# A causal attention with two softmaxes per head: geometric scores as row tiles, maximum items spread evenly, the split of the shift on GpSimd

## The chip, the cores and the metric

The kernel runs on one core of one Trainium2 chip. A core has a matrix engine (TensorE, PE in the rows), VectorE (DVE), ScalarE (ACT), GpSimd (POOL), SyncE (SP), which only starts transfers here, and 16 DMA engines. The metric is the device time of the whole program in microseconds (us), the median of several runs. Nothing is shared with another core.

## The reference

The program is a half-step of a mixture-of-experts layer, an attention, and the same half-step again, on 2048 tokens of 128 channels. The change touches the attention alone:

```
q, k, v = xn @ Wq.T, xn @ Wk.T, xn @ Wv.T        # 8 heads of 16 channels, rotary on q and k
scores   = q k^T * scale,  causal                 # "main"
attn     = softmax(scores);      out = attn @ v
qp, kp   = q[..., :3] . dir, k[..., :3] . dir     # one number per token and head
geo      = qp[:, None] * kp[None, :], causal      # "geometric"
geo_attn = softmax(geo);         geo_out = geo_attn @ v
out      = out + head_scales * (geo_out - out)
```

So each head has two matrices of scores, 2048 x 2048 and causal, and both go through an exponential and a product with v.

## The kernel before

Each fp32 operand of the main scores is split into three bf16 parts, and the six products of parts that matter are stacked, which makes 96 rows of contraction (`qt`, `kt`). Three more rows hold the negative maximum of a query's scores, again in three parts (the shift), against rows of ones; so the exponential needs no bias. The geometric scores have 12 rows per head: 9 products of parts and 3 of the shift. `lay_out` writes the keys of all heads as 96 rows (`gk`). For the queries there are eight copies of 96 rows (`gq`), each with all rows but one head's set to zero; six are made by ScalarE and two by GpSimd at the start of `attend`.

`attend` goes over 4 pairs of heads. A pair has 4 chunks of 512 queries (c = 0 to 3), and chunk c has 4c + 4 key tiles of 128 (j), the last four of which cross the diagonal. One (c, j) is a step: 40 steps in a pair, 160 in all, of which 96 are full (512 queries) and 64 diagonal (512, 384, 256 and 128 queries, each 16 times). A step of one head is a main product (L1108), a geometric product (L1110) and, on the diagonal, two more products that add the mask of 128 columns (L1114). ScalarE then takes the exponential of both kinds of one head at once (L1214), and TensorE multiplies them with v in fp32 (L1154): two heads and two kinds make four products with 32 columns of weights each, which start together in four column strips of the array. An fp32 product runs as two instructions, so a step shows eight.

The shift of a chunk needs the maximum of its scores before its steps begin. This is done in items. An item is a product of 128 queries with up to 512 keys (L1129, with the mask product L1132 on the diagonal) and a maximum over it by VectorE (L1274), through two buffers `max_ps`. There are 80 items in a pair. After the last item of a chunk (a unit), VectorE reduces to the shift (L1260) and splits it into three parts in four small operations (L1262 to L1265); TensorE turns it (L1137, also counted as an item), VectorE copies it (L1282) and SyncE stores it into `qt` (L1250). At the end of a chunk VectorE copies the sums (L1291), TensorE turns them (L1161), and VectorE divides and mixes (`mix`, L1297 to L1304).

Order is written out by hand. In step st TensorE does: scores of step st+1 for head 0, one item, scores for head 1, one item, values of step st, further items. `quota` gives each step of a pair its items: 4 in steps 0 to 2, 3 in 3 to 16, 2 in 17 to 24, 1 in 25 to 38. The first three pairs run as a hardware loop (`Fori`) whose body addresses heads by a register; the fourth is written out after it.

## Time and profile before

| | |
|---|---|
| median of 3 runs | 708.03 us (704.59 to 708.58) |
| the profiled execution, its own time | 709.24 us |
| its span | 707.4 us |
| busy: PE, DVE, ACT, POOL | 544.4, 402.2, 397.8, 135.0 us |
| the attention's products, first exponential to last | 214.0 to 598.6 us of the span |

The profile is of one execution. Busy time of TensorE is the union of its matmuls' modelled durations, which overlap: a matmul is pipelined, so what it costs is the distance from its start to the next start. The granted clock is the share of TensorE's full clock of 2.4 GHz that was granted; 0.5 is 1.2 GHz.

### The profile page before, as it was taken

The numbers are of one execution on the slowest core, as the hardware profiler recorded it, in microseconds if no ns is written. First come the engines' busy times: TensorE is split into PE (matmuls) and PEld (weight loads), VectorE is DVE, ScalarE is ACT, GpSimd is POOL, SyncE is SP. The second block draws the span as 40 slices with busy tenths as digits, with TensorE's granted clock in tenths as the row PEclk, the third lists the DMA queues.
The fourth block names the chain that finished last, engine by engine and source line by source line (L and its number), as shares of the span: only waits on it lengthen the run. The fifth ranks groups of instructions, "written<-read, shape, count | busy, mean of one in ns | idle before, by whom it ended". The sixth has DMA issues, their size and how long they took to land. (4 is left out here: it accounts for less than half of the span.)

```text
span 707.4 us, 12446 instructions
## 1 busy us (share of the span) xinstructions
PE 544.4 (77%) x3848; PEld 282.5 (40%) x3848; DVE 402.2 (57%) x1036; ACT 397.8 (56%) x652; POOL 135.0 (19%) x132
## 2 busy tenths in 40 slices
PE   3269922553259999999999969999999998534993
PEld 3259911232123433243332323332333322434993
DVE  4646627786386775348764248863388410654662
ACT  2136613442274677866678827678756787312662
POOL 0057742663040000000000000000000000004775
PEclk9999965775557999999999979999999999755997
DMA  8423130018970000000000000000000000021320
GB/s 281 145 39 53 40 94 4 1 45 158 219 114 2 2 1 3 1 1 0 0 0 0 0 4 1 1 1 1 2 1 1 1 1 0 1 62 32 53 51 18
DMA packets 28567, 25.39 MB, mean 36 GB/s; under 512 B 4038, under 2 KB 25967, under 8 KB 28515
## 3 DMA queue, kind: packets, MB, share of 16 engines
q1 hardware_dynamic: 25574, 19.52, 11.6%
q0 software_dynamic: 2944, 5.22, 3.5%
q8 instruction: 31, 0.51, 0.3%
q14 instruction: 18, 0.15, 0.1%
HBM read 17.21 MB, written 8.32 MB: 36 GB/s over the span
## 5 line engine op out<-in xcount | busy, mean ns | idle before, releaser
L1214 ACT ACTIVATE prob_a<-score_ps 128x1024 f32<-128x1024 f32 (+3 forms) x320 | 271.4, 894 | 117.6 <-PE score_ps L1114 62.9
L1274 DVE TENSOR_REDUCE part_max<-max_ps 128x1 f32<-128x512 f32 (+3 forms) x304 | 177.5, 610 | 118.2 <-PE max_ps L1132 64.2
L1154 PE MATMUL acc_ps<-prob_a,va 128*32 128x512 f32 (+3 forms) x1280 | 151.8, 546 | 0.0
L1108 PE MATMUL score_ps<-qt,kt 99*128 (+3 forms) x320 | 114.1, 357 | 9.6 <-issue 5.4
L1129 PE MATMUL max_ps<-kt,qt 96*128 (+3 forms) x304 | 108.5, 362 | 13.9 <-PEq L879 10.8
L1110 PE MATMUL score_ps<-gq,gk 96*128 (+3 forms) x320 | 113.0, 353 | 0.0
L1108 PEld LDWEIGHTS score_ps<-qt,kt 99*128 (+1 forms) x320 | 31.3, 98 | 92.1 <-ACT prob_a L1214 49.6
L1129 PEld LDWEIGHTS max_ps<-kt,qt 96*128 (+1 forms) x304 | 29.7, 99 | 89.1 <-DVE part_max L1274 40.3
L1227 POOL COPY va<-v_rows 128x128 f32 (+1 forms) x9 | 3.0, 329 | 303.2 <-PE acc_ps L1154 303.2
L465 POOL DMA_INDIRECT rows_second<-rows_dram_second,gather_index_second x23 | 22.3, 970 | 140.1 <-SPq L427 133.4
L1154 PEld LDWEIGHTS acc_ps<-prob_a,va 128*32 128x32 f32 x1280 | 25.4, 108 | 44.4 <-issue 37.0
L1110 PEld LDWEIGHTS score_ps<-gq,gk 96*128 96x128 bf16 x320 | 31.8, 99 | 12.6 <-issue 1.4
L1114 PE MATMUL score_ps<-cb 128*128 128x128 bf16 x256 | 36.2, 224 | 0.0
L501 ACT ACTIVATE hT_second<-hid_ps_second,w_of_second 128x128 f32<-128x128 f32 x92 | 26.3, 368 | 13.9 <-PE hid_ps_second L526 13.8
L501 ACT ACTIVATE hT_first<-hid_ps_first,w_of_first 128x128 f32<-128x128 f32 x92 | 26.2, 368 | 13.9 <-PE hid_ps_first L526 13.8
L465 POOL DMA_INDIRECT rows_first<-rows_dram_first,gather_index_first x23 | 22.3, 968 | 45.6 <-POOLq L232 38.9
L1291 DVE COPY acc_rows<-acc_ps 128x512 f32<-128x512 f32 x16 | 10.9, 683 | 34.4 <-PE acc_ps L1154 34.4
L1114 PEld LDWEIGHTS score_ps<-cb 128*128 128x128 bf16 x256 | 24.7, 101 | 14.0 <-issue 2.1
L1132 PE MATMUL max_ps<-cb 128*128 128x128 bf16 x118 | 26.6, 226 | 0.0
L526 PE MATMUL hid_ps_second<-xn_col_second,w_of_second 128*128 128x128 f32 x184 | 26.2, 289 | 0.0
L526 PE MATMUL hid_ps_first<-xn_col_first,w_of_first 128*128 128x128 f32 x184 | 26.2, 289 | 0.0
L535 PE MATMUL y_ps_first<-w,hT_first 128*128 x184 | 24.5, 276 | 0.6 <-ACT hT_first L501 0.6
(271 smaller groups left out, 701.2 us busy)
## 6 DMA issues: line engine op xcount, KB each, us to landing
w<-in_W SPq DMA_DIRECT2D x16, 256.0 KB, 6.3
parts_dram<-gq SPq DMA_DIRECT2D x4, 768.0 KB, 7.3
kt<-parts_dram SPq DMA_DIRECT2D x8, 256.0 KB, 11.2
qt<-parts_dram SPq DMA_DIRECT2D x4, 384.0 KB, 12.6
rows_dram_first<-x_rows SPq DMA_DIRECT2D x1, 1056.0 KB, 6.1
rows_dram_second<-x_rows SPq DMA_DIRECT2D x1, 1056.0 KB, 6.0
x_rows<-in_x SPq DMA_DIRECT2D x4, 256.0 KB, 3.8
x_rows<-x_dram_first SPq DMA_DIRECT2D x4, 256.0 KB, 4.0
```

Source lines behind the costliest of these rows:

```text
L465: nc.gpsimd.indirect_dma_start(rows[:, b, :], None, rows_dram, at).then_inc(gathered[b % LANES], 16)
L501: last = nc.scalar.activation(hT[n][:, f, :], hid_ps[n][:, f, :], ACT.Silu, bias=w1[b % W1_AHEAD][:, F + f:F + f + 1])
L526: last = nc.tensor.matmul(hid_ps[n][:, f, :], w1[b % W1_AHEAD][:, f * P:(f + 1) * P], xnT[n][:], start=True, stop=True)
L535: last = nc.tensor.matmul(y_ps[n][:, 0:C], hT[n][:, f, :], k.w2[:, bass.ds(e * F + f * P, P)], start=(f == 0), stop=(f == KF - 1))
L1108: nc.tensor.matmul(score_ps[:, hd, 0, off:], k.kt[:, bass.ds(h, 1), j * P:(j + 1) * P].rearrange("k a t -> k (a t)"), k.qt[:, bass.ds(h, 1 ...
L1110: last = nc.tensor.matmul(score_ps[:, hd, 1, off:], k.gk[:, j * P:(j + 1) * P], k.gq[:, bass.ds(h, 1), q].rearrange("k a t -> k (a t)"), s ...
L1114: last = nc.tensor.matmul(score_ps[:, hd, kind, off:off + P], k.cbf("ident"), k.cbf("future_t"), start=False, stop=True)
L1129: last = nc.tensor.matmul(m[:, 0:width], k.qt[0:KQ, bass.ds(h, 1), q0:q0 + P].rearrange("k a t -> k (a t)"), k.kt[0:KQ, bass.ds(h, 1), w * ...
L1132: last = nc.tensor.matmul(m[:, i * P:(i + 1) * P], k.cbf("ident"), k.cbf("future"), start=False, stop=True)
L1154: last = nc.tensor.matmul(acc_ps[c % 2][o:o + 32, off:], k.va[:, j, hd, :], prob[:, (st % 2) * 2 + hd, kind, off:], start=(j == 0), stop=( ...
L1214: nc.scalar.activation(prob[:, (st % 2) * 2 + hd, :, off:], score_ps[:, hd, :, off:], ACT.Exp).then_inc(exp_done, 1)
L1274: v.tensor_reduce(part_max[:, c % 2, hd * 4 + i, w:w + 1], m[:, 0:width], AX.X, ALU.max).then_inc(item_out, 1)
```

## The change

Geometric scores. Every head now gets 32 rows of its own, of which 12 are used, and four heads fill one set of 128 partitions; `gk` and `gq` are both two such sets (`HALVES`). The product of a head reads 12 rows that start at partition 0, 32, 64 or 96, and the built program gives it a tile of 32 rows and 128 columns of the array at that row. The two heads of a pair are at neighbouring tiles and write different banks. The eight masked copies are gone. In `lay_out` 64 transposes and eight copies stand where 32 and four stood, and the memory is cleared at the greater width.

Order. Scores are now grouped by kind: main of both heads, geometric of both heads, and an exponential takes one kind of both heads. The mask of a diagonal geometric score is written first and the score added to it, so the two row tiles stand next to each other. Steps of a chunk alternate full and diagonal ones. The loop is written out for all 160 steps. `prob_a` has three slots instead of two. `va` holds all heads from the start; no copy per pair. `turn_acc` of a pair's last chunk now comes two steps later, as for the others.

Items. `spread` gives each step the fewest items that keep all later due times, which are four steps ahead of a chunk's begin. It comes to 4, 4, 4, 4, 4, then 3 per step to step 22, 2 per step to step 143, and none in the last 16. The mask is no longer a product: VectorE takes the maximum of the columns left of the diagonal block and, in one custom instruction, adds the mask to the 128 columns of the block and takes its maximum. The shift's split goes to GpSimd, on two buffers.

```diff
+                if diagonal(st):
+                    for hd in range(2):
+                        nc.tensor.matmul(score_ps[:, GEO, hd, off:off + P], k.cbf("ident"), k.cbf("future_t"), start=True, stop=False,
+                                         skip_group_check=True)
...
+                for hd in range(2):
+                    h = pair * 2 + hd
+                    own = slice(h % 4 * QUAD, h % 4 * QUAD + GR)
+                    last = nc.tensor.matmul(score_ps[:, GEO, hd, off:], k.gk[own, h // 4, j * P:(j + 1) * P],
+                                            k.gq[own, h // 4, q], start=not diagonal(st), stop=True, skip_group_check=diagonal(st))
...
-        quota = [4] * 3 + [3] * 14 + [2] * 8 + [1] * 14 + [0] * 1
+            now = max([-(-(by - done) // (step - st)) for step, by in due if step > st], default=len(items) - done)
...
-                        width = CH if w < c else (i + 1) * P
-                        v.tensor_reduce(part_max[:, c % 2, hd * 4 + i, w:w + 1], m[:, 0:width], AX.X, ALU.max).then_inc(item_out, 1)
+                            if i:
+                                v.tensor_reduce(row[:, DIAGONAL + 1:DIAGONAL + 2], m[:, 0:i * P], AX.X, ALU.max)
+                            if n >= 2:
+                                dve.wait_ge(item_out, n - 1)
+                            v.tensor_tensor_reduce(masked[n % 2][:], m[:, i * P:(i + 1) * P], k.cbf("future"), 1.0, -3e38, ALU.add, ALU.max,
+                                                   row[:, DIAGONAL:DIAGONAL + 1]).then_inc(item_out, 1)
...
+            for u in range(len(UNITS)):
+                rows, parts = shift[u % 2][:].rearrange("p (h i) -> p h i", i=4), shift_parts[u % 2]
+                pool.wait_ge(shift_ready, u + 1)
+                if u >= 2:
+                    pool.wait_ge(item_out, turned_at[u - 2])
+                s.link(v.tensor_copy(parts[:, :, 0, :], rows))
+                s.link(v.tensor_tensor(rows, rows, parts[:, :, 0, :], ALU.subtract))
+                s.link(v.tensor_copy(parts[:, :, 1, :], rows))
+                v.tensor_tensor(parts[:, :, 2, :], rows, parts[:, :, 1, :], ALU.subtract).then_inc(parts_ready, 1)
```

TensorE, one full step in the loop's body before (scores of the next step with two items between, then the values; REGISTER_ALU and ISA rows set a head's address):

```order
L1104 REGISTER_ALU
L1108 MATMUL score_ps<-qt,kt 128x512
L1110 MATMUL score_ps<-gq,gk 128x512
L1122 REGISTER_ALU
L1129 MATMUL max_ps<-kt,qt 128x512
L1104 REGISTER_ALU
L1108 MATMUL score_ps<-qt,kt 128x512
L1110 MATMUL score_ps<-gq,gk 128x512
L1122 REGISTER_ALU
L1129 MATMUL max_ps<-kt,qt 128x512
L1154 MATMUL acc_ps<-prob_a,va 32x512 x4
```

The same engine now, a full step and the diagonal one that follows it:

```order
L1143 MATMUL score_ps<-qt,kt 128x512 x2
L1180 MATMUL max_ps<-kt,qt 128x512 x2
L1164 MATMUL score_ps<-gq,gk 128x512 x2
L1197 MATMUL acc_ps<-prob_a,va 32x128 x4
L1180 MATMUL max_ps<-kt,qt 128x512
L1143 MATMUL score_ps<-qt,kt 128x512 x2
L1147 MATMUL score_ps<-cb 128x128 x2
L1180 MATMUL max_ps<-kt,qt 128x512 x2
L1159 MATMUL score_ps<-cb 128x128 x2
L1164 MATMUL score_ps<-gq,gk 128x512 x2
L1197 MATMUL acc_ps<-prob_a,va 32x512 x4
```

The two geometric products (L1164, before L1110) now stand together between products over the whole array and the values in column strips, so the kind of tile changes three times in a step and not twice; the mask products of items (L1132) are gone.

VectorE at the end of a unit before (the last maximum, the reduction to the shift, its split, the next item):

```order
L1274 TENSOR_REDUCE part_max<-max_ps 128x1
L1260 TENSOR_REDUCE shift<-part_max 128x8
L118 REGISTER_ALU
L1262 CAST shift_parts<-shift 128x2x4
L118 REGISTER_ALU
L1263 TENSOR_TENSOR shift<-shift,shift_parts 128x8
L118 REGISTER_ALU
L1264 CAST shift_parts<-shift 128x2x4
L118 REGISTER_ALU
L1265 TENSOR_TENSOR shift_parts<-shift,shift_parts 128x2x4
```

And now, with three full items and the first two diagonal ones of the next unit:

```order
L1276 TENSOR_REDUCE shift<-part_max 128x8
L1287 TENSOR_REDUCE part_max<-max_ps 128x1 x3
L1293 ISA masked,part_max<-max_ps,cb 128x128
L1293 ISA part_max 128x1
L1302 COPY shiftT<-max_ps 24x128
L1287 TENSOR_REDUCE part_max<-max_ps 128x1 x3
L1290 TENSOR_REDUCE part_max<-max_ps 128x1
L1293 ISA masked,part_max<-max_ps,cb 128x128
L1293 ISA part_max 128x1
```

The four operations of the split have left VectorE; a diagonal item, one instruction before, is now a masked maximum in two instructions (L1293 twice) and, but for the first block, a maximum of the columns to its left (L1290).

## Rows read from the trace of the kernel before

**Rows 1.** Windows: length, busy (count) of PE, PEld, DVE, ACT, POOL; clock; DMA.

```profile
196.50:214.00 17.50, 10.67 (x46) 5.31 (x47) 16.10 (x35) 12.95 (x8) 7.15 (x2) 0.60 0.60 94
214.00:310.20 96.20, 95.40 (x666) 34.70 (x663) 55.59 (x119) 68.10 (x80) 0.69 (x2) 0.96 0.01 2
310.20:405.40 95.20, 93.24 (x678) 34.42 (x677) 57.14 (x124) 67.83 (x81) 0.99 (x3) 1.00 0.00 0
405.40:508.20 102.80, 95.81 (x677) 35.21 (x676) 57.40 (x124) 67.95 (x80) 0.99 (x3) 0.95 0.01 2
508.20:598.60 90.40, 88.05 (x635) 29.87 (x638) 42.19 (x89) 67.54 (x80) 0.29 (x1) 1.00 0.00 1
```

**Rows 2.** Timeline of PE, a full step with one item: start, us, what.

```profile
488.06 1.06 PE L1154 MATMUL acc_ps<-prob_a,va 128*32 128x512 f32 x8
489.06 0.39 PE L1108 MATMUL score_ps<-qt,kt 99*128 x1
...
489.72 0.38 PE L1108 MATMUL score_ps<-qt,kt 99*128 x1
489.94 0.38 PE L1110 MATMUL score_ps<-gq,gk 96*128 x1
490.25 1.07 PE L1154 MATMUL acc_ps<-prob_a,va 128*32 128x512 f32 x8
```

**Rows 3.** Timeline of PE, from a diagonal step's masks to the values.

```profile
403.85 0.28 PE L1114 MATMUL score_ps<-cb 128*128 128x128 bf16 x2
404.05 0.64 PE L1154 MATMUL acc_ps<-prob_a,va 128*32 128x256 f32 x8
```

**Rows 4.** Timelines of PE and ACT in the last chunk, steps without items.

```profile
577.04 0.39 PE L1108 MATMUL score_ps<-qt,kt 99*128 99x512 bf16 x1
...
579.01 0.39 PE L1108 MATMUL score_ps<-qt,kt 99*128 99x512 bf16 x1
...
573.51 3.91 ACT L1214 ACTIVATE prob_a<-score_ps 128x1024 f32<-128x1024 f32 x4 [0.52 <-PE score_ps L1110]
577.69 3.91 ACT L1214 ACTIVATE prob_a<-score_ps 128x1024 f32<-128x1024 f32 x4 [0.26 <-PE score_ps L1110]
```

**Rows 5.** Timeline of DVE and PE at the loop's third entry.

```profile
407.33 0.66 PE L1161 MATMUL acc_ps<-cf,acc_rows 128*128 128x128 f32 x4 [0.81 <-DVE acc_rows L1291]
...
409.08 0.29 DVE L1304 TENSOR_TENSOR mixed<-scaled 128x128 f32 x1
...
413.35 0.50 PE L1108 MATMUL score_ps<-qt,kt 99*128 x1 [5.37 <-issue]
```

**Rows 6.** Groups by form on DVE in the loop: busy, mean ns of one, idle before.

```profile
L1274 DVE TENSOR_REDUCE part_max<-max_ps 128x1 f32<-128x512 f32 x212 | 140.4, 688 | 71.1 <-PE max_ps L1129 52.0 <-PE max_ps L1132 17.5
L1291 DVE COPY acc_rows<-acc_ps 128x512 f32<-128x512 f32 x15 | 10.2, 683 | 9.7 <-PE acc_ps L1154 9.7
L1274 DVE TENSOR_REDUCE part_max<-max_ps 128x1 f32<-128x128 f32 x28 | 8.0, 286 | 13.0 <-PE max_ps L1132 12.6 <-issue 0.3
L1265 DVE TENSOR_TENSOR shift_parts<-shift,shift_parts 128x8 bf16<-128x8 f32 x14 | 2.3, 167 | 0.5
```

**Rows 7.** Timeline of DVE in `lay_out`: nearest rows to the new instruction.

```profile
171.68 0.42 DVE L964 TENSOR_TENSOR_SCAN kd_upto<-kdT 128x128 f32<-128x128 f32 x1
...
176.53 0.29 DVE L982 TENSOR_TENSOR geo_max<-g_upto_ps,dots 128x128 f32<-128x128 f32 x1 [0.58 <-PE g_upto_ps L933]
```

**Rows 8.** Timeline at the first unit's end: the split beside GpSimd's masked copies.

```profile
200.08 3.59 POOL L1234 TENSOR_TENSOR gq<-mixed,cf 96x2048 bf16<-96x2048 bf16 x1
...
200.74 2.96 DVE L1262 CAST shift_parts<-shift 128x8 bf16<-128x8 f32 x1
```

**Rows 9.** Timeline of `lay_out`: POOL's first, some of PE's, SP's last.

```profile
170.63 1.38 POOL L917 MEMSET gka<- 128x1536 bf16 x1 [3.18 <-POOLq L661]
...
184.70 1.06 PE L939 MATMUL g_turn_ps<-cb,gka 128*96 128x128 bf16 x8
...
192.06 3.79 SPq L653 DMA_DIRECT2D kt<-parts_dram  x4
```

More of the change, by code:

```diff
@@ L45 @@
 GR = PARTS * PARTS + PARTS
+QUAD = 32
+HALVES = H * QUAD // P
 class Columns:
@@ new lines, in unit_items, with spread @@
+def unit_items(u):
+    own = [("scores", u, hd, i, w) for hd in range(2) for i in range(4) for w in range(UNITS[u][1] + 1)]
+    own[-1] = own[-1] + ("ends",)
+    return own
+def plan(units):
+    items = unit_items(units[0])
+    for u in units[1:]:
+        own = unit_items(u)
+        items += own[:4] + [("turn", u - 1)] + own[4:]
+    return items + [("turn", units[-1])]
+def spread(items):
+    due, n = [], 0
+    for n, item in enumerate(items):
+        if item[0] == "turn":
+            due.append((BEGINS[item[1]] - 4, n + 1))
+    out, done = [], 0
+    for st in range(len(STEPS)):
+        now = max([-(-(by - done) // (step - st)) for step, by in due if step > st], default=len(items) - done)
+        now = max(now, 0)
+        out.append(items[done:done + now])
+        done += now
+    assert done == len(items)
+    return out
@@ L1195, in _ @@
             pe.wait_ge(k.ones_laid, 16)
[L1196 to L1204 removed]
+            pe.wait_ge(item_out, N_FIRST)
```

432 lines of the change are left out of this document (193 added, 239 removed).

## The prediction

> **What bounds the kernel now.** I read the page first (section 2: from slice 13 to 33 TensorE is at 9 tenths, ScalarE at 5 to 8, VectorE at 3 to 8), then the windows by stage, then timelines inside a pair. The windows [rows 1] show the four pairs at 96.2, 95.2, 102.8 and 90.4 us, together 384.6 of the span's 707.4, each with TensorE busy for 88 to 96 us, ScalarE for 68 and VectorE for 42 to 57. So TensorE sets the time, and I need what it pays by the start of one product to the start of the next, since the modelled durations overlap.
>
> A full step [rows 2]: from one product of 512 columns to the next is 0.22 us; from the last score to the values 0.31, so 0.09 more; from the values to the next step's score 1.00, where four passes of 512 columns would be 4 x 0.21 = 0.85, so 0.15 more. I read the 0.09 (and as much of the 0.15) as the price of changing between the whole array and the column strips. On the diagonal the two masks and the change take 0.20 [rows 3], so a mask is 0.055. A full step without its items is thus 4 x 0.22 + 0.09 + 1.00 = 1.97 us, and steps without items show just that, 577.04 to 579.01 [rows 4]. ScalarE needs 4.18 us for four exponentials, 2.09 per step, there: 3.91 of work and 0.26 of waiting [rows 4]. It ends only the steps without items.
>
> The diagonal steps of a chunk have 512, 384, 256 and 128 columns, 0.53 us in one product together. Four products are 2.13, 16 masks 0.9, the values 4 x 0.53 + 4 x 0.24 = 3.1: 6.2 us a chunk. A pair has 24 full steps, 4 such fours, 48 full items of 0.22 and 32 diagonal ones of 0.14 + 0.055, and 2.4 for turning sums and shifts: 47.3 + 24.8 + 10.6 + 6.3 + 2.4 = 91.4 us. The second pair takes 95.2; 3.8 are waits. One of these is in the rows: the last chunk's sums are turned before the next scores, and TensorE waits 0.81 for VectorE's copy [rows 5]. Another is in the third pair alone: after the loop's back edge TensorE issues nothing for 5.4 us [rows 5], and the clock falls to 0.95 over that pair [rows 1].
>
> **The change, part by part.** The sum is made against the profiled execution's own 709.2 us, 1.2 above the median.
>
> Geometric scores on TensorE. Two products of 12 rows in two row tiles that write two banks. No row of before shows two row tiles. The nearest thing is the values, where four strips of columns start together: eight products of 512 columns take 1.00, not 8 x 0.43 [rows 2]. I take it that the two run together: the pair costs one product's 0.22, which saves 0.22 per full step and 0.53 per chunk's diagonal steps. If they take turns they save nothing. Against it stands one more change of tile per step. I take 0.09 for it, as the strips show; from below it is 0, from above 0.25 (the 0.16 by which a product's own 0.38 us outlast its 0.22, plus 0.09 of weights). A full step falls to 2 x 0.22 + 0.09 + 0.22 + 0.09 + 1.00 = 1.84 us, a chunk's diagonal steps to 6.2 - 0.53 + 0.36 = 6.0.
>
> The Trainium skill, "TensorEngine Tiling (Array Packing)", section Tiling Modes, says that different tiles load weights and multiply in parallel, and also that a change of the tiling mode drains TensorE. By the first half the sum is the one made here; the second half is what speaks against the change, and by it the price of a full drain is the dear end, the slower rival below. This trace agrees with both for strips of columns, with 0.09 for the change.
>
> Masks of items. 0.055 less on each of 112 items in the loop, inside the item terms below. VectorE pays: 32 diagonal items a pair. Its maximum costs 0.29 for 128 columns and 0.69 for 512 [rows 6], so 0.134 per block; the old mean is 0.49. New: the columns to the left, mean 0.32 (nothing for the first block, then 0.29, 0.42, 0.55); the masked maximum of 128 columns, between the 0.29 of a product of two tensors and the 0.42 of a scan [rows 7]; and the one-element instruction behind it, at most the 0.17 of an operation on 8 elements [rows 6]. With 0.05 of gaps this is 0.83 to 0.96; I take 0.89, so 0.37 more per item with its gaps.
>
> Even items. By the step lists, the first pair gets 110 items (77 in its first 24 steps), the second and third 80, the last 40. Where VectorE was filled by bursts of four and three, it now gets two per step, 1.6 us of work beside steps of 1.93 (diagonal) to 2.27 us, and that holds in pairs two and three. In the first pair it does not: 45 full items x 0.72, 29 diagonal x 0.89, three chunks' copy (0.68) and mix (407.99 to 409.37, 1.38 [rows 5]) and 1.2 for shifts give 66 us, where TensorE needs 56 for those 24 steps. VectorE ends them.
>
> Written-out loop and the later turn. The 5.4 us of issue and the half clock behind it go, and so does the wait of 0.81 at each pair's end. Queued behind the sums' turn is now one step's scores, already given. What is late next is TensorE's own work.
>
> The pairs:
> First: 66 for 24 steps, then 12 x 1.84 + 6.0 + 21 x 0.22 + 1.6 + 0.6 = 35 us for 16: 101, against 96.2, so +4.8.
> Second and third: 24 x 1.84 + 4 x 6.0 + 45 x 0.22 + 31 x 0.135 + 2.4 = 84.7, and 2 for waits (half of before's, since the pair's end is gone): 86.7, so -8.5 and -16.1.
> Last: 44.2 + 24.0 + 28 x 0.22 + 1.5 + 2.3 = 78.2; its last 12 full steps are ended by ScalarE at 2.09 and not 1.84, +3; waits 1: 82.2, so -8.2.
> Together -28.0.
>
> Before the loop. The split's first operation took 2.96 us beside a GpSimd product of 3.59 that ended at 203.67, and ended with it at 203.70 [rows 8]. These copies are gone, so 2.8 go, and 0.6 for the split itself. The 16 diagonal items of the first two units cost VectorE 16 x 0.37 = 5.9 more, and TensorE's first scores wait for its last maximum. Sum +2.4 (with the ends of the item's price, 1.4 to 3.6). ScalarE's six copies ended earlier than that and were covered.
>
> The Trainium skill, "GPSIMD Engine Reference", section Key points, says that GpSimd shares its SBUF interfaces with VectorE and that the two contend. The trace agrees with 2.96 us for an operation of 0.17. By it the new split on GpSimd could hold VectorE up, but its four operations have 8 elements.
>
> `lay_out`. 64 transposes at 1.06 for eight [rows 9] are 8.5 us from 182.1, with the last copy until 192; two memsets of 4096 elements take 2 x 3.7 from 170.6 (1.38 for 1536 [rows 9]) and end at 178, before VectorE's copies into `gqa` begin at 179.7. SyncE issues its last load at 192.06 + 3.79 = 195.85 [rows 9], and the stage ends by that: 0. If the cover were gone it would be 4.
>
> Third slot of `prob_a`: values of step st-1 stand ahead of the scores of st+1 on TensorE, so ScalarE never waited for a slot: 0. Split on GpSimd: four operations of 0.17 to 0.3 plus their waits, 1 to 1.5 us, then TensorE's turn is due one to three steps later: 0; if it came late, each of 14 units would hold TensorE for under 1 us. The queue of SyncE is empty for this; its two stores have four steps, 8 us, as before.
>
> Sum: 709.2 - 28.0 + 2.4 = 683.6, and 1.2 less against the median: I forecast **683 us**.
>
> **The rivals.**
> VectorE becomes the bound. If a diagonal item costs 1.19 and not 0.89 (two instructions that read the accumulator back are not in the trace), the first pair's 24 steps and the opening get 29 x 0.3 + 16 x 0.3 = 13.5 more, and VectorE's 79 us of 87 in pairs two and three leave 3 of waits in each: 703.
> The row tiles take turns. +0.22 x 96 + 0.53 x 16 = 29.6, of which 4.2 hide behind VectorE in the first pair and 2.6 behind ScalarE at the end: 706, no change. For it: no row shows them together. Against: strips do run together.
> The changes in and out of row tiles are dear, the slower side. At 0.25 each instead of 0.09, at two places in each of 160 steps, 51 us are added, some 10 hidden: 724. It decides from 0.20 per change, where the 26 us are gone. For it: a product outlasts its slot by 0.16; against: the strips' change does not pay that.
> More than forecast. The masked maximum is cheap (0.2), the first pair stays with TensorE's 91 + 2, waits vanish: -7, -4, -2, and 2 before the loop: 668 to 672.
>
> **How the numbers follow.** Forecast 0.54 (its own range 676 to 691), more 0.13, VectorE 0.13, taking turns 0.10, dear changes 0.10. A measurement of this kernel tells 0.5% (3.5 us) from no change, so faster is below 704.5: forecast, more, and nine tenths of VectorE, 0.79. Same is nine tenths of taking turns and the rest of VectorE, 0.10; slower the dear changes and a tenth of taking turns, 0.11. The range leaves out the dear changes and a part of each neighbour: 668 to 705.
>
> **What would show each step.** Two L1164 starts within 0.02 us of each other and the values 0.31 behind them; a full step with two items at 2.27 to 2.30; L1293 of 128 columns at 0.29 to 0.42; the first 24 steps ended by VectorE and lasting some 66 us; no issue gap at a pair's begin; the last 12 full steps at 2.05 to 2.1. Starts 0.22 apart, or 0.4 from the last item to L1164, would make it wrong.

## The result

The changed kernel takes 696.39 us in the median of 4 runs (695.26 to 697.52), the kernel before 706.79 (704.59 to 708.58, 4 runs). The ratio is 0.9854 with a 95% interval of 0.9818 to 0.9891: 1.5% faster. Forecast were 683 us. The time lies inside the range, but less than half of the forecast gain came. The profiled execution took 697.52 us, its span is 695.7.

The windows by stage of the changed kernel, as in [rows 1] (length; busy time and count of PE, PEld, DVE, ACT, POOL; granted clock; share of the DMA engines; GB/s): what lies ahead of the loop, the first pair's 24 steps, its other 16, the second, third and fourth pair, and all behind the loop. Below them, of the kernel before, all behind its loop.

```profile
195.20:209.96 14.76, 9.67 (x31) 3.55 (x31) 12.90 (x56) 1.49 (x3) 1.57 (x8) 0.50 0.70 113
209.96:276.00 66.04, 61.50 (x414) 20.94 (x413) 46.74 (x139) 41.35 (x49) 2.35 (x12) 0.94 0.01 2
276.00:311.89 35.89, 35.40 (x248) 10.62 (x247) 21.12 (x63) 27.75 (x32) 1.23 (x7) 1.00 0.00 1
311.89:400.20 88.31, 86.92 (x642) 28.57 (x641) 52.78 (x155) 67.69 (x81) 2.68 (x14) 1.00 0.01 2
400.20:488.00 87.80, 86.73 (x642) 28.55 (x640) 53.27 (x158) 67.69 (x80) 3.13 (x16) 1.00 0.01 1
488.00:584.76 96.76, 90.56 (x598) 25.76 (x596) 32.12 (x84) 67.59 (x80) 1.57 (x8) 0.88 0.00 1
584.76:695.74 110.98, 69.15 (x517) 64.74 (x517) 58.08 (x195) 41.85 (x133) 45.31 (x46) 0.77 0.15 34
```

```profile
598.49:707.41 108.92, 66.84 (x521) 63.17 (x517) 57.36 (x195) 41.59 (x133) 45.13 (x46) 0.78 0.15 35
```

Against [rows 1], from the first exponential of a pair to that of the next:

| | before | after | forecast of the difference | measured |
|---|---|---|---|---|
| start of the loop | 214.05 | 209.96 | +2.4 | -4.1 |
| first pair | 96.2 | 101.9 | +4.8 | +5.7 |
| second | 95.1 | 88.3 | -8.5 | -6.8 |
| third | 102.8 | 87.8 | -16.1 | -15.0 |
| fourth | 90.3 | 96.8 | -8.2 | +6.5 |
| behind the loop | 108.9 | 111.0 | 0 | +2.1 |
| span | 707.4 | 695.7 | -25.6 | -11.7 |

Three pairs came within 2 us of the forecast, and the loop begins 6.5 us earlier than forecast. The fourth pair is off by 14.7, and its granted clock is 0.88 where the second and third pair have 1.00. The timelines of TensorE, VectorE and GpSimd in the fourth pair, at the last item of the last chunk (step 139; start, us, engine, line, what, and in brackets the idle time before and what ended it), show why:

```profile
531.41 0.60 PE L1143 MATMUL score_ps<-qt,kt 99*128 99x512 bf16 x2
531.85 0.38 PE L1180 MATMUL max_ps<-kt,qt 96*128 96x512 bf16 x1
534.48 0.22 PE L1184 MATMUL max_ps<-cb,shift_parts 128*24 128x128 bf16 x1 [2.25 <-POOL shift_parts L1255]
534.63 0.41 PE L1164 MATMUL score_ps<-gq,gk 12*128 12x512 bf16 x2
...
535.56 1.03 PE L1143 MATMUL score_ps<-qt,kt 99*128 99x512 bf16 x2
...
532.27 0.56 DVE L1290 TENSOR_REDUCE part_max<-max_ps 128x1 f32<-128x384 f32 x1 [1.18 <-PE max_ps L1180]
532.75 0.28 DVE L1293 CUSTOM_DVE_ANT_0 masked<-max_ps,cb 128x128 f32<-128x128 f32 x1
532.95 0.08 DVE L1293 DVE_READ_ACCUMULATOR2_ANT part_max<- 128x1 f32 x1
533.07 0.20 DVE L1276 TENSOR_REDUCE shift<-part_max 128x8 f32<-128x40 f32 x1
...
533.33 0.19 POOL L1252 CAST shift_parts<-shift 128x8 bf16<-128x8 f32 x1 [34.94 <-DVE shift L1276]
...
534.13 0.20 POOL L1255 TENSOR_TENSOR shift_parts<-shift,shift_parts 128x8 bf16<-128x8 f32 x1
```

The item that ends the chunk and the turning of its shift stand in one step, so the whole chain lies between two neighbours on TensorE: item (531.85), VectorE's maxima (532.27 to 533.27), GpSimd's four pieces (533.33 to 534.33), turning (534.48). TensorE idles for 2.25 us. Directly behind it two score products take 1.03 us where they took 0.60: the next windows say that the granted clock is 0.50, the 1.2 GHz level, from 535.0 to 558.8, and 1.00 again behind it.

```profile
535.00:558.80 23.80, 23.80 (x102) 4.96 (x102) 1.84 (x5) 13.17 (x14) 0.00 (x0) 0.50 0.00 1
558.80:584.80 26.00, 22.47 (x162) 5.03 (x160) 0.00 (x0) 21.77 (x26) 0.00 (x0) 1.00 0.00 1
```

At half clock the steps without items take 3.4 to 4.3 us from score to score instead of 2.0. By this reading 2.25 us of wait cost some 12 us. The first two experiments test it.

### The profile page after: what moved, and what is told of

It is laid out like the page before. It is cut to its first block and busy times, and to the rows that moved or that the text cites. A ratio compares the mean times of both kernels' runs of the same rounds, so it can differ in the third digit from the quotient of the medians.

```text
span 695.7 us, 10949 instructions
## 1 busy us (share of the span) xinstructions
PE 538.1 (77%) x3752; PEld 266.2 (38%) x3752; DVE 398.7 (57%) x1199; ACT 389.4 (56%) x648; POOL 143.5 (21%) x185
## 5 line engine op out<-in xcount | busy, mean ns | idle before, releaser
L1287 DVE TENSOR_REDUCE part_max<-max_ps 128x1 f32<-128x512 f32 x186 | 123.9, 687 | 50.5 <-PE max_ps L1180 49.1
L1180 PE MATMUL max_ps<-kt,qt 96*128 96x512 bf16 (+3 forms) x304 | 89.9, 359 | 9.3 <-PEq L880 4.4
L1143 PE MATMUL score_ps<-qt,kt 99*128 99x512 bf16 (+3 forms) x320 | 90.2, 365 | 5.7 <-DVE part_max L1293 2.8
L1143 PEld LDWEIGHTS score_ps<-qt,kt 99*128 99x128 bf16 x320 | 21.3, 98 | 100.7 <-ACT prob_a L1241 83.8
L1164 PE MATMUL score_ps<-gq,gk 12*128 12x512 bf16 (+3 forms) x320 | 58.8, 364 | 1.2 <-ACT prob_a L1241 1.0
L1290 DVE TENSOR_REDUCE part_max<-max_ps 128x1 f32<-128x128 f32 (+2 forms) x88 | 37.1, 422 | 36.3 <-PE max_ps L1180 36.2
L1180 PEld LDWEIGHTS max_ps<-kt,qt 96*128 96x128 bf16 x304 | 28.0, 99 | 52.6 <-DVE part_max L1287 18.9
L1293 DVE CUSTOM_DVE_ANT_0 masked<-max_ps,cb 128x128 f32<-128x128 f32 x118 | 33.3, 282 | 10.3 <-PE max_ps L1180 10.1
L1164 PEld LDWEIGHTS score_ps<-gq,gk 12*128 12x128 bf16 x320 | 15.1, 91 | 41.3 <-issue 26.4
L536 PE MATMUL y_ps_second<-w,hT_second 128*128 x184 | 24.4, 276 | 0.6 <-ACT hT_second L502 0.6
```

What stands on the lines that cost most here:

```text
L536: last = nc.tensor.matmul(y_ps[n][:, 0:C], hT[n][:, f, :], k.w2[:, bass.ds(e * F + f * P, P)], start=(f == 0), stop=(f == KF - 1))
L1143: last = nc.tensor.matmul(score_ps[:, MAIN, hd, off:], k.kt[:, pair * 2 + hd, j * P:(j + 1) * P], k.qt[:, pair * 2 + hd, q], start=True, s ...
L1164: last = nc.tensor.matmul(score_ps[:, GEO, hd, off:], k.gk[own, h // 4, j * P:(j + 1) * P], k.gq[own, h // 4, q], start=not diagonal(st), ...
L1180: nc.tensor.matmul(m[:, 0:width], k.qt[0:KQ, h, q0:q0 + P], k.kt[0:KQ, h, w * CH:w * CH + width], start=True, stop=True).then_inc(item_rea ...
L1287: v.tensor_reduce(row[:, DIAGONAL - c + w:DIAGONAL - c + w + 1], m[:], AX.X, ALU.max).then_inc(item_out, 1)
L1290: v.tensor_reduce(row[:, DIAGONAL + 1:DIAGONAL + 2], m[:, 0:i * P], AX.X, ALU.max)
```

## The experiments

All ran against the kernel before on their own chip, whose median there was 706.4 to 708.7 us. "The kernel with the turning moved" is the one of the first experiment.

**1. The last turning two steps later.**

```diff
         step_items = spread(later)
+        step_items[139], step_items[141] = step_items[139][:-1], step_items[139][-1:]
```

> Of the changed kernel only one item is moved: the turning of the last chunk's shift (the transpose that stands in step 139 right behind the chunk's last item) goes to step 141; all else stays. Theory A (in the last pair TensorE waits 2.4 us for the chain last item, VectorE maximum, four GpSimd pieces, because item and turning stand in one step, and the granted clock then falls for 23.9 us): the wait goes, steps 140 to 151 take 2.0 to 2.1 us instead of 3.4 to 4.6, the last pair takes 82 to 86 us instead of 96.8, and the kernel 682 to 686 us. Rival B (the clock falls because steps without items on row tiles leave TensorE too little to do, whatever the turning does): the granted clock is 0.5 for some 20 us in the last pair all the same, the last pair stays over 94 us and the kernel at 693 to 698.

Measured: 684.4 us (683.66 to 685.2), ratio 0.9666 (0.9618 to 0.9715). The fourth pair takes 85.0 us instead of 96.8; the others keep theirs (101.8, 88.3, 87.8).

```profile
486.23:571.20 84.97, 80.25 (x598) 24.42 (x596) 32.12 (x84) 67.37 (x80) 1.58 (x8) 1.00 0.01 1
```

The granted clock of that window is 1.00. Theory A holds, rival B falls: the same steps without items, on the same row tiles, keep the full clock. One item's place was worth 12.0 us. The forecast missed 13.4, but that is a sum of errors of both signs, which the section on the prediction takes apart.

**2. The wait kept, but filled.** Of the changed kernel, ahead of the last turning:

```diff
                     else:
+                        if item[1] == len(UNITS) - 1:
+                            for _ in range(10):
+                                nc.tensor.matmul(m[:], k.qt[0:KQ, 0, 0:P], k.kt[0:KQ, 0, 0:CH], start=True, stop=True)
                         pe.wait_ge(parts_ready, item[1] + 1)
```

> The changed kernel as it is, the last turning in step 139 behind the chunk's last item, but with ten products of 512 columns (0.21 to 0.22 us each, 2.2 us in all) on TensorE between that item and the turning, into the bank that the turning then overwrites: the wait for the split stays, TensorE is busy in it. Nothing uses what they compute. Theory A (what brings the granted clock down is that TensorE stands idle there, just ahead of the steps without items): the clock stays at 1.00 through the last pair, whose steps take 1.8 to 2.3 us; the last pair 85 to 87 us, the kernel 683 to 687. Rival (the steps without items bring the clock down by themselves, and moving the turning helped by another way): the clock falls near 535 us for 10 us or more all the same, the kernel 691 to 697.

Measured: 686.09 us (684.94 to 689.63), ratio 0.9710 (0.9667 to 0.9752). TensorE's timeline at the place:

```profile
530.44 0.38 PE L1180 MATMUL max_ps<-kt,qt 96*128 96x512 bf16 x1
530.66 2.32 PE L1185 MATMUL max_ps<-kt,qt 96*128 96x512 bf16 x10
532.98 0.23 PE L1187 MATMUL max_ps<-cb,shift_parts 128*24 128x128 bf16 x1
```

And the window of the fourth pair:

```profile
486.59:573.46 86.87, 82.35 (x608) 25.41 (x606) 32.13 (x84) 67.43 (x80) 1.56 (x8) 1.00 0.00 1
```

The turning comes 2.54 us behind the item, as late as in the changed kernel (2.63), yet the clock stays at 1.00 and the pair is 9.9 us shorter. What the changed kernel paid for was less the delay (86.9 - 85.0 = 1.9 us) than TensorE's idleness in it (the other 9.9). This profile is of the fastest execution; one of the four took 689.63 us at a mean clock of 0.891, where the others have 0.897 to 0.899, so the clock may have fallen in it somewhere. The Trainium skill, "TensorE: Matmul & The Clock Gate", says in Part 1 that the array's clock is set by how busy TensorE has been recently; the trace agrees, full clock with the filled wait, half clock with the bare one.

**3. The turning one step later.**

```diff
-        step_items[139], step_items[141] = step_items[139][:-1], step_items[139][-1:]
+        step_items[139], step_items[140] = step_items[139][:-1], step_items[139][-1:]
```

> The changed kernel with the last turning moved by one step only, from 139 to 140. The chain from the last item to the turning took 2.6 us and a step takes 2.0, so some wait of up to 0.6 us stays. Theory A (the granted clock fell because of a wait of 2.4 us; one of half a us, as other chunks' turnings have, doesn't bring it down): the granted clock stays at 1.00 in the last pair, the kernel 684 to 686 us. Rival (any wait in the steps without items brings it down): the last pair over 93 us, the kernel 693 or more.

Measured: 687.88 us, but spread: 684.79, 685.05, 690.71 and 694.84. The profile is of the 690.71:

```profile
533.26 0.60 PE L1145 MATMUL score_ps<-qt,kt 99*128 99x512 bf16 x2 [0.28 <-ACT prob_a L1243]
534.56 0.22 PE L1186 MATMUL max_ps<-cb,shift_parts 128*24 128x128 bf16 x1 [0.69 <-POOL shift_parts L1257]
```

The window of half clock behind it:

```profile
534.90:548.50 13.60, 13.60 (x52) 2.16 (x50) 0.82 (x2) 6.98 (x9) 0.00 (x0) 0.50 0.01 2
```

The remaining wait is 0.69 us, 0.28 for ScalarE shortly ahead of it, and the clock still fell, for 13.6 us. Theory A's "one of half a us doesn't bring it down" was wrong for this execution, and the rival is wrong for the two of 685 us, whose mean clock is 0.895 and 0.896 as in experiment 1 (0.883 and 0.879 in the slower two). In the profile of experiment 1, waits of 0.28 and 0.31 us close together at the same place (531.42 and 532.34) left the clock at 1.00. With waits of this size the fall comes in some executions and not in others, so it widens the time as much as it raises it.

**4. The split back on VectorE,** the turning still in step 139.

```diff
...
-                v.tensor_reduce(shift[u % 2][:], ..., negate=True).then_inc(shift_ready, 1)
+                s.link(v.tensor_reduce(shift[u % 2][:], ..., negate=True))
+                s.link(v.tensor_copy(parts[:, :, 0, :], rows))
+                s.link(v.tensor_tensor(rows, rows, parts[:, :, 0, :], ALU.subtract))
+                s.link(v.tensor_copy(parts[:, :, 1, :], rows))
+                v.tensor_tensor(parts[:, :, 2, :], rows, parts[:, :, 1, :], ALU.subtract).then_inc(parts_ready, 1)
...
```

> The changed kernel with the split of the shift back on VectorE (four linked small operations behind the maximum over a chunk's items), GpSimd empty; the turnings stand where they stood, the last one still in step 139. Theory A (what matters is that the last turning stands in one step with the item that ends its chunk; GpSimd's four operations of 0.19 to 0.20 us are only 1.0 us of the 2.4 us wait): VectorE's four take some 0.6 to 0.8 us, TensorE still waits 1.9 to 2.2 us in step 139, and the clock falls all the same; 693 to 699 us. Rival C (the move to GpSimd is the cause; without it the wait is too short for the clock to fall): the last pair under 88 us and the kernel 682 to 688.

Measured: 705.56 us (701.63 to 707.1), ratio 0.9957 (0.9900 to 1.0013), 9 us above the changed kernel. TensorE waits there too, as theory A says; rival C falls:

```profile
538.94 0.22 PE L1184 MATMUL max_ps<-cb,shift_parts 128*24 128x128 bf16 x1 [1.99 <-DVE shift_parts L1269]
```

The time is above both forecasts. The windows give 0.5 us more ahead of the loop (15.3), 2.1 in the first pair (104.0), 0.5 in each of the next two, and 4.1 in the last (100.9), whose granted clock is 0.83 against 0.88: it was at 0.50 from 540.9 to 554.5 us, behind the wait for the turning, and again from 571.6 to the pair's end.

```profile
571.60:593.16 21.56, 21.56 (x80) 2.62 (x73) 0.00 (x0) 12.93 (x14) 0.00 (x0) 0.50 0.00 0
```

The second fall stands behind six waits for ScalarE of 0.29 to 0.51 us within 9.5 us, around the narrow steps of the last chunk. The changed kernel and experiments 1, 2 and 3 have the same six waits and kept 1.00 behind them, so these 4.1 us are not shown to come from the split. The other 3.6 us are what GpSimd's split is worth outside the last pair; the prediction had counted 0.6 of them ahead of the loop and nothing in the pairs. The chain itself is hardly shorter on either engine (VectorE's four take 0.17 each at 0.20 apart, GpSimd's 0.19 to 0.20 at 0.27).

**5. Both heads on one row tile.**

```diff
-                    own = slice(h % 4 * QUAD, h % 4 * QUAD + GR)
+                    own = slice(pair * 2 % 4 * QUAD, pair * 2 % 4 * QUAD + GR)
```

> The changed kernel with both heads' geometric products on the first head's 32 rows, so on one row tile instead of two; the second head's geometric scores are thereby computed from the first head's rows. Nothing else moves. Theory (two row tiles run beside each other and that is worth 0.21 us in a full step, less in the narrow ones, wherever TensorE sets the pace; the first 24 steps are set by VectorE and gain little): TensorE's geometric products cover 100 us or more instead of 58.8, the second and third pair take 97 to 103 us instead of 88, the kernel 710 to 725 us. Rival (TensorE has slack in the steps, ScalarE or VectorE setting them): under 5 us more.

Measured: 738.29 us (736.88 to 742.47), ratio 1.0437 (1.0377 to 1.0497), more than expected. The geometric products now cover 93.5 us instead of 58.8 (100 or more were expected). Full steps of both kernels, the changed one first:

```profile
384.14 0.60 PE L1180 MATMUL max_ps<-kt,qt 96*128 96x512 bf16 x2
384.67 0.39 PE L1164 MATMUL score_ps<-gq,gk 12*128 12x512 bf16 x2
384.98 1.07 PE L1197 MATMUL acc_ps<-prob_a,va 128*32 128x512 f32 x8
```

```profile
397.76 0.60 PE L1164 MATMUL score_ps<-gq,gk 12*128 12x512 bf16 x2
398.29 1.07 PE L1197 MATMUL acc_ps<-prob_a,va 128*32 128x512 f32 x8
```

Its windows of the second and the fourth pair:

```profile
318.31:412.34 94.03, 93.58 (x642) 29.21 (x641) 52.87 (x155) 68.54 (x80) 2.56 (x13) 1.00 0.01 2
505.97:624.07 118.10, 114.97 (x598) 27.66 (x596) 32.27 (x84) 68.75 (x80) 1.58 (x8) 0.72 0.00 1
```

In two tiles the pair of products has one duration, 0.39, and the values come 0.31 behind its start; in one tile they are 0.60 and 0.53: 0.22 per full step, as forecast. That makes 5.7 and 5.8 us in the second and third pair (94.0 and 93.6, where 97 to 103 were expected), and 6.5 in the first, where the prediction would have hidden it behind VectorE. The last pair's excess, 118.1 against 96.8 us, is mostly the clock, 0.72 against 0.88, and it takes the kernel past the expected 725.

**6. The items' masks back on TensorE.**

```diff
...
+                        if w == c:
+                            last = nc.tensor.matmul(m[:, i * P:(i + 1) * P], k.cbf("ident"), k.cbf("future"), start=False, stop=True)
...
-                            v.tensor_tensor_reduce(masked[n % 2][:], m[:, i * P:(i + 1) * P], k.cbf("future"), ...)
+                            v.tensor_reduce(row[:, DIAGONAL:DIAGONAL + 1], m[:, 0:(i + 1) * P], AX.X, ALU.max).then_inc(item_out, 1)
```

> The changed kernel with the mask of the diagonal maximum items put back on TensorE (one product of 128 columns into the item's bank, then one maximum on VectorE over the item's whole width), instead of VectorE's masked maximum. Theory (a diagonal item's mask costs VectorE some 0.21 us start to start, and TensorE 0.055 to 0.06 us): the start of the loop comes 1 to 3 us earlier, the first pair, whose first 24 steps VectorE sets, takes 97 to 99 us instead of 101.9, the second and third pair 88 to 90; the last pair keeps its wait and its fallen clock; the kernel 692 to 697 us. Rival (the mask on VectorE is free everywhere, and the mask on TensorE is not): the first pair stays at 101 to 103 and the others take 2 us more each, 699 to 703 us.

Measured: 695.01 us (688.37 to 699.51), ratio 0.9785 (0.9712 to 0.9857), not to be told from the changed kernel by time. The windows tell more, though the profile is of the slowest execution, 699.51 us (the fastest, 688.37, had a mean clock of 0.900 against 0.885). What lies ahead of the loop, and the first pair:

```profile
195.36:209.19 13.83, 9.04 (x47) 4.57 (x47) 12.09 (x28) 1.45 (x3) 1.58 (x8) 0.75 0.76 119
209.19:311.72 102.53, 98.72 (x699) 34.07 (x698) 66.00 (x129) 69.26 (x81) 3.74 (x19) 0.97 0.01 1
```

Ahead of the loop, where VectorE sets the pace, 16 diagonal items get 0.93 us shorter together, 0.06 each. In the first pair nothing is gained (102.5 against 101.9), nor in the second (89.3 against 88.3): there the masks cost TensorE up to 1 us and VectorE's relief brings nothing. So for the first pair the rival was right, and the theory, which had VectorE set its first 24 steps, was wrong.

**7. The old bursts of items.**

```diff
-        step_items = spread(later)
+        quota = [4] * 3 + [3] * 14 + [2] * 8 + [1] * 14 + [0] * 1
...
+            step_items.append(later[at:at + quota[st % 40]])
...
+        step_items[busy[-1] + 1] = [step_items[busy[-1]].pop()]
```

> The changed kernel with the maximum items in the bursts of the kernel before (per pair 4 in each of 3 steps, 3 in 14, 2 in 8, 1 in 14, none in 1) instead of the even spread; the last chunk's turning falls one step behind the item that ends the chunk (139 after 138), as before. To be read against the kernel with only the last turning moved (684.4 us; pairs 101.8, 88.3, 87.8, 85.0). Theory (TensorE sets nearly every step, so where its items stand matters little in the sum; bursts only add waits for the two banks): the first pair gets lighter, 94 to 98 us, the second and third 90 to 94, the last 84 to 88, in sum 2 to 8 us more: 686 to 692 us. Rival (the even spread is the main gain of the change): 8 to 16 us more, 693 to 700.

Measured: 702.36 us (700.76 to 706.02, 10 runs), ratio 0.9918 (0.9889 to 0.9947): 18 us above the kernel with the turning moved, past the rival's bound even.

```profile
210.27:306.98 96.71, 91.70 (x635) 28.98 (x633) 54.81 (x160) 68.80 (x80) 3.13 (x16) 0.96 0.00 1
306.98:401.73 94.75, 89.85 (x646) 28.84 (x644) 55.65 (x164) 68.68 (x81) 3.13 (x16) 1.00 0.01 1
496.49:590.03 93.54, 85.48 (x614) 26.01 (x612) 40.80 (x108) 68.34 (x80) 1.56 (x8) 1.00 0.00 1
```

The third pair takes 94.8. The last one, at full clock, takes 93.5 where 84 to 88 were expected; it has 58 items here against 40, and TensorE idles for 8.1 us of it against 4.7.

In the second pair TensorE is idle for 4.9 of 94.75 us where it was idle for 1.4 of 88.3. The pair has 84 items in bursts and 80 in the even spread, which is worth 0.9 of the 6.4 us (an estimate, 4 x 0.22). Read with experiment 5: the pair takes 94.0 with even items on one row tile, 94.75 with row tiles in bursts, and 88.3 with both. The kernel before, which has neither, takes 95.1; but it also differs in the order of the products, the place of the masks and the loop, and no run takes both parts out of the changed kernel. So each part, taken out alone, costs about 6 us; that most of the gain needs both together is suggested by these four numbers and not shown. The argument for it is that in bursts TensorE waits at the two banks for VectorE, and what a row tile saves can be lost in that wait.

**8. Plain order of a chunk's steps** (with the turning moved).

```diff
-    return [j for both in zip(full, own) for j in both] + full[4:]
+    return full + own
```

> The changed kernel with the last turning moved to step 141, and the steps of a chunk in plain order, full ones first and its four diagonal ones last, instead of alternating. To be read against the same kernel with alternating steps, 684.4 us. Theory (a narrow diagonal step gives ScalarE slack that the full step beside it uses; TensorE sets the pace either way, so little hangs on the order): 1 to 5 us more, 685 to 689. Rival (narrow steps in a row are ended by the hand-over from score to exponential to values, 0.2 to 0.5 us each): 8 to 20 us more, 692 to 704. Other rival (no difference): 683 to 686.

Measured: 682.33 us (679.76 to 685.89), ratio 0.9630 (0.9556 to 0.9703). None of the three expectations: the time can't be told from 684.4, but in the profile the loop takes 357.6 us instead of 362.8, with pairs of 101.7, 86.8, 86.6 and 82.6. In these two profiles the alternation of full and diagonal steps costs 5 us of the loop and gives none. Part of it shows in the last pair, where TensorE idles for 4.7 of 85.0 us in alternating order and for 2.9 of 82.6 in plain order: once the items have ended, alternating narrow steps wait six times for ScalarE (0.29 to 0.52 us). The rest was not followed up. The four executions spread over 6 us with mean clocks of 0.885 to 0.894, which hides a gain of this size in the median.

**9. Two slots instead of three** (`SLOTS = 2`, with the turning moved).

> The changed kernel with the last turning moved to step 141, and two probability slots instead of three, so that ScalarE's exponential of a step waits for the values of two steps before instead of three. To be read against 684.4 us. Theory (the prediction's: the third slot costs and gives nothing, because the values of step n - 2 are done before the score of step n is): 683.5 to 686 us. Rival (the third slot is what keeps ScalarE from waiting on TensorE in the full steps): 3 to 10 us more, mostly as idle time of ScalarE behind the values.

Measured: 684.08 us (683.02 to 684.31), ratio 0.9640 (0.9576 to 0.9703); pairs of 101.3, 88.3, 87.8 and 84.7. The third slot is worth nothing, as forecast.

**10. The third item ahead of the values** (on experiment 8's kernel).

```diff
                     geo_scores(st + 1)
+                at = 3 if len(step_items[st]) > 2 else 2
+                run_items(step_items[st][2:at], counts[st] + 2)
                 values(st)
-                run_items(step_items[st][2:], counts[st] + 2)
+                run_items(step_items[st][at:], counts[st] + at)
```

> The changed kernel with the last turning in step 141 and the steps of a chunk in plain order (682.3 us), and with the third item of the steps that have three or four put between the geometric scores and the values instead of behind the values. Theory (in the first pair, which takes 101.7 us against 86.8 of the second for 30 items more, TensorE and VectorE alternate over two banks, and an item placed earlier lets VectorE start earlier, against one more change of tile in 25 steps): the first pair 97 to 101 us, the kernel 679 to 682. Rival (the third item stands too close behind the two before it, and TensorE waits for its bank ahead of the values instead of behind them): the first pair 103 to 108 us, the kernel 684 to 690.

Measured: 689.76 us (682.72 to 692.57, 8 runs), ratio 0.9761 (0.9730 to 0.9792); the first pair takes 104.8 us. (The steps with three or four items are steps 0 to 24; the even spread gives three per step up to step 24, not 22.) For the first pair the rival was right: TensorE idles for 7.7 us of it against 4.8 in experiment 8. Why the third item waits longer there was not followed up. That the kernel's time also fell into the rival's range is luck: the profile is of the fastest execution, 682.72, with a mean clock of 0.895; those near 690 have 0.88, so the clock fell in them and no profile shows where.

**11. Items due a step later,** and the masks of the first two chunks' items on TensorE (on experiment 8's kernel).

```diff
-            due.append((BEGINS[item[1]] - 4, n + 1))
+            due.append((BEGINS[item[1]] - (4 if item[1] == len(UNITS) - 1 else 3), n + 1))
...
+                        if w == c and u < 2:
+                            last = nc.tensor.matmul(m[:, i * P:(i + 1) * P], k.cbf("ident"), k.cbf("future"), start=False, stop=True)
...
```

> The changed kernel with the last turning in step 141 and plain order (682.3 us), with the items of all chunks but the last due one step later (3 steps ahead of a chunk instead of 4: two steps of four items in the first pair instead of five), and with the masks of the first two chunks' items on TensorE, where only VectorE's pace counts. Theory: the part ahead of the loop gets 0.8 to 1.0 us shorter (as with all masks on TensorE), the first pair 0 to 2 us; 679 to 682 us in all. Rival (a chunk's shift comes too late, and the first step of a chunk waits for its transfer): the first pair 1 us longer or more, 682 to 686 us.

Measured: 680.11 us (678.47 to 683.86, 6 runs), ratio 0.9624 (0.9588 to 0.9660); the first pair takes 101.1 us, the last 85.6. In the last one the turning in step 141 is now nearly too late, since the narrow steps stand right ahead of the last chunk:

```profile
534.05 0.60 PE L1145 MATMUL score_ps<-qt,kt 99*128 99x512 bf16 x2 [0.48 <-DMA qt<-shiftT]
...
535.83 0.60 PE L1145 MATMUL score_ps<-qt,kt 99*128 99x512 bf16 x2 [0.50 <-ACT prob_a L1246]
536.75 0.43 PE L1166 MATMUL score_ps<-gq,gk 12*128 12x512 bf16 x2 [0.31 <-ACT prob_a L1246]
```

The window of the pair:

```profile
483.05:568.69 85.64, 82.76 (x598) 25.15 (x596) 31.92 (x84) 67.37 (x80) 1.56 (x8) 0.96 0.00 1
```

Behind three waits of 0.48, 0.50 and 0.31 us the clock is 0.50 for 6.8 us (537.0 to 543.8), the only such stretch in the pair; the next expectation's further 3.4 us are not in it. The profile of experiment 8 has the same three waits at the same place and kept 1.00:

```profile
537.25 0.61 PE L1145 MATMUL score_ps<-qt,kt 99*128 99x512 bf16 x2 [0.52 <-DMA qt<-shiftT]
```

**12. The last chunk's items two steps earlier** (on experiment 11's kernel).

```diff
-            due.append((BEGINS[item[1]] - (4 if item[1] == len(UNITS) - 1 else 3), n + 1))
+            due.append((BEGINS[item[1]] - (6 if item[1] == len(UNITS) - 1 else 3), n + 1))
...
-        step_items[139], step_items[141] = step_items[139][:-1], step_items[139][-1:]
+        step_items[137], step_items[139] = step_items[137][:-1], step_items[139] + step_items[137][-1:]
```

> The kernel of the later due (680.1 us: plain order, masks of the first two chunks' items on TensorE, items due 3 steps ahead), with the last chunk's items done in step 137 instead of 139 and its turning in step 139 instead of 141. In that kernel the first score of the last chunk waited 0.48 us for the transfer of the shift, and 0.5 and 0.3 us for ScalarE behind it, and the granted clock was 0.5 for 6.8 and 3.4 us of the last pair. Theory (it is short waits of TensorE close together, just ahead of the steps without items, that bring the clock down; with the turning two steps earlier none is left): no wait for a transfer in the last pair, the granted clock 1.00 through it, the last pair 82.3 to 83.5 us instead of 85.6, the kernel 676.5 to 679.5. Rival (two more steps without items give ScalarE's pace two more steps and the clock falls in some executions all the same): 680 to 684 us.

Measured: 679.12 us (678.04 to 680.03, 6 runs), ratio 0.9602 (0.9570 to 0.9633), the fastest of all, 2.5% below the changed kernel.

```profile
209.56:312.94 103.38, 97.79 (x663) 31.77 (x661) 70.27 (x204) 69.72 (x81) 3.91 (x20) 0.96 0.01 1
486.49:567.48 80.99, 78.70 (x594) 24.16 (x592) 30.01 (x78) 67.25 (x80) 1.56 (x8) 1.00 0.00 1
```

The last pair is at full clock and takes 81.0 us, under the expected range; the first pair takes 2.3 us more, since four items moved into it from the last. The wait for the transfer is gone, but the two for ScalarE behind it are not, against the expectation:

```profile
537.74 0.61 PE L1145 MATMUL score_ps<-qt,kt 99*128 99x512 bf16 x2 [0.50 <-ACT prob_a L1246]
```

What speaks for the theory of short waits is that the six executions, which spread over 5.4 us with mean clocks of 0.885 to 0.896 in experiment 11, now spread over 2 with 0.899 to 0.902. The profile alone does not show it, as experiment 8's kept its clock with all three waits.

## Why the prediction was wrong

**The step that failed** is the one that costs the split on GpSimd: "TensorE's turn is due one to three steps later: 0; if it came late, each of 14 units would hold TensorE for under 1 us." That holds for 13 of the 14 units whose turns stand in the steps. For the last one the turn stands in the same step as the item ahead of it, step 139, which the lists of items show. The chain was priced too short: 1 to 1.5 us were taken for GpSimd alone, which is what it needed; with VectorE's maxima and the hand-overs it is 2.6 from item to turning, and TensorE idles for 2.25 where the prediction said under 1. And the stall was priced by its own length, where the clock's fall behind it (0.50 for 23.8 us) made it cost 12.0 (experiment 1), 9.9 of them for the idleness (experiment 2). [Rows 5] and the third pair's window in [rows 1] had shown such a fall, 0.95 over a pair behind a stall of 5.4 us; I used it only as a gain to be had, and did not ask whether the change makes a new one. With the turning moved the kernel takes 684.4 against the forecast 683, and that this is so near is luck in part: in that profile the loop begins 8.1 us before the forecast, takes 6.2 more than forecast, and what lies behind it takes 2.5 more.

**Row tiles: right.** The two starts in a tile pair lie 0.003 us apart, the products cover 58.8 us instead of twice a product's length, and taking them apart costs 0.22 per full step (experiment 5). A full step with two full items takes 2.29 us, where 2.27 to 2.30 were named:

```profile
388.21 0.60 PE L1143 MATMUL score_ps<-qt,kt 99*128 99x512 bf16 x2
...
390.50 0.60 PE L1143 MATMUL score_ps<-qt,kt 99*128 99x512 bf16 x2
```

From the first item's start to the values' it is now 0.53 + 0.31 = 0.84 for two items (384.14 to 384.98), where 3 x 0.22 + 2 x 0.09 is 0.84: the change of tile costs the 0.09 that was taken for it. The rivals "take turns" and "dear changes" are out, and so is "VectorE becomes the bound": in the second and third pair VectorE is busy for 53 of 88 us.

**The diagonal item on VectorE: mis-sized.** Taken were 0.37 more per item, 5.9 us ahead of the loop. Experiment 6 measures 0.06 per item, 0.9 us. The groups by form and VectorE's timeline in the changed kernel show why:

```profile
L1293 DVE CUSTOM_DVE_ANT_0 masked<-max_ps,cb 128x128 f32<-128x128 f32 x117 | 33.0, 282 | 10.1 <-PE max_ps L1180 10.0
L1293 DVE DVE_READ_ACCUMULATOR2_ANT part_max<- 128x1 f32 x127 | 10.6, 83 | 0.0
```

```profile
197.52 0.28 DVE L1293 CUSTOM_DVE_ANT_0 masked<-score_ps,cb 128x128 f32<-128x128 f32 x1
...
197.73 0.29 DVE L1290 TENSOR_REDUCE part_max<-score_ps 128x1 f32<-128x128 f32 x1
197.93 0.28 DVE L1293 CUSTOM_DVE_ANT_0 masked<-score_ps,cb 128x128 f32<-128x128 f32 x1
```

The masked maximum takes 0.28, the cheap end, and the read behind it 0.08 and not 0.17. But the main error is that the sum added durations and gaps, where VectorE's operations overlap as TensorE's do: the masked maximum with its read takes 0.21 from start to start (197.52 to 197.73), a plain maximum 0.20 for 128 columns (197.73 to 197.93) and 0.60 for 512. Counted so, a diagonal item costs 0.46 on the mean and not 0.89, and the old one 0.40, which makes the measured 0.06. So the part of the sum ahead of the loop came out on the other side: the forecast's 3.4 us of savings less 0.9 is 2.5, and its length fell by 2.7 (17.5 to 14.8). The other 1.3 us, an earlier start, can't be told from scatter: in eight profiles of kernels that are alike up to there the loop begins between 208.4 and 211.2 us.

**The first pair: right number, wrong reason.** Its 24 steps took 66.0 us and were forecast at 66, "VectorE ends them". But VectorE is busy for 46.7 of them and TensorE for 61.5; less work for VectorE gained nothing (experiment 6) and 0.21 less per step for TensorE is worth 6.5 (experiment 5). TensorE ends them, together with its waits, which come to 4.5 us. The forecast had TensorE need 56 us for these steps; it left out those waits, and that the granted clock is 0.50 in the first 7.4 us of the pair, as it was in the first 7.7 before (an estimate from their length: 3.7 us). That the mis-sized price of an item came out at the same 66 is luck.

**Second and third pair:** 88.3 and 87.8 for 86.7, the mechanism right; the written-out loop has no stall at a pair's head. What the prediction did not ask is whether its row tiles would pay as much without the even items (experiment 7 suggests not). The alternation, not priced at all, costs some 5 us of the loop in the profiles (experiment 8): without it the loop takes 357.6 us, where the forecast had 356.6. The new split held VectorE up nowhere that shows: 13 maxima of 512 columns ran beside it, at 0.68 us in the mean, against 0.69 for the others.

**Last pair:** 85.0 at full clock (experiment 1) for 82.2. ScalarE ends the steps without items, at 2.0 and not 2.09; but TensorE idles for 4.7 us where 1 was allowed, about half of it around the last chunk's narrow steps (experiment 8). **Third slot:** 0, right (experiment 9). **`lay_out`:** 0, right. The last load's issue still ends it, as in [rows 9], at 194.55 us here and at 195.75 in experiment 8's profile, against 195.85 before.

```profile
190.86 3.69 SPq L654 DMA_DIRECT2D kt<-parts_dram  x4
```

**Open:** the 2.1 us behind the loop, in code that the change does not touch. The clock there is 0.77 against 0.78. It is 111.4 us long in experiment 1 and 109.1 to 112.1 in the thirteen profiles since the change, against 108.9 in the one before, so part of the 2.1 may be scatter between executions. No experiment was made on it.

## What to carry to other kernels

When a chain goes out to another engine and back, look at each place, the last one above all, for how much other work stands between the two ends on the busiest engine: here 13 chunks had a step or more and the fourteenth had none. Price a stall of TensorE not by its length but with the clock that it may lose behind it; if it can't be moved, useless products in it can be cheaper than idling, as they were here. And test an overlap together with the spread of the work around it: here taking either out cost about 6 us of a pair, and the kernel without either was not 12 us slower but 6.8.

## What was not expected of the hardware

A wait of 2.25 us of TensorE was followed by a granted clock of 0.50 for 23.8 us, and waits of 0.28 and 0.69 us close together by 13.6 us of it in one profile and, by the times, by none in two of four executions. Three waits of 0.5, 0.5 and 0.3 us were followed by 6.8 us of it in one kernel's profile and by none in another's. Ten products that nobody reads, in place of the wait of 2.25, kept the clock at 1.00.

Two products of 12 rows in different row tiles started 0.003 us apart and cost one product's time; they write two different banks. A masked maximum of 128 columns with its accumulator read cost VectorE 0.21 us from start to start, where a plain maximum of as many columns cost 0.20. GpSimd's four small operations ran 0.27 us apart at 0.19 to 0.20 each, VectorE's 0.20 apart at 0.17: for such small pieces the two engines differ little, and what GpSimd gave was that VectorE was free (3.6 us).
